# A recurrent residual chain on one core: the RNN's input terms are laid into PSUM by ScalarE, filler products go to TensorE, and the last output block leaves in two halves

**Trace summary.** One profiled execution on the slowest core, in us unless ns is written; L12 is line 12 of the kernel. 1 busy time (PEld: TensorE's weight loads), 2 busy tenths in 40 slices (PEclk: granted clock), 3 DMA queues, 4 the chain that ended last, 5 costly groups with the idle time before them and its releaser, 6 DMA issues.

```text
span 1338.8 us, 57736 instructions
## 1 busy us (share of the span) xinstructions
PE 1252.3 (94%) x23011; PEld 1097.2 (82%) x23011; DVE 1101.9 (82%) x8252; ACT 743.4 (56%) x2920; POOL 0.6 (0%) x6
## 2 busy tenths in 40 slices
PE   9999999999999999999999999999999999986433
PEld 8888888888988898988888888888888888875432
DVE  5888878888888888888878878888887888878775
ACT  4766655656665666664646455554645555553442
POOL 0000000000000000000000000000000000000000
PEclk8999989999999999998999999999999999995555
DMA  5364110010100101010020010100101010020000
GB/s 167 115 213 159 66 66 11 11 55 14 50 11 11 50 19 50 11 43 10 11 96 18 11 64 12 42 18 11 57 11 49 26 36 32 11 65 3 10 3 9
DMA packets 28603, 57.76 MB, mean 43 GB/s; under 512 B 3161, under 2 KB 12973, under 8 KB 27565
## 3 DMA queue, kind: packets, MB, share of 16 engines
q1 hardware_dynamic: 28180, 54.03, 12.1%
q10 hardware_dynamic: 152, 0.04, 0.0%
HBM read 34.67 MB, written 19.40 MB: 40 GB/s over the span
## 4 chain that ended last, share of the span: by engine, by line
PE 78%; DVE 15%; ACT 3%; issue 1%; DVEq 0%; ACTq 0%
PE z_half L656 29%; PE up L656 19%; PE down L656 19%; PE z_rnn L656 7%; PE bulk L656 4%; DVE prod L1356 2%; DVE cell L1362 2%; ACT cell L1051 2%; DVE zs L1350 2%; DVE h_seq L1373 2%; DVE h L1378 2%; DVE o_scaled L1367 1%; DVE h L1374 1%; ACT z_half L1072 1%; DVE rnn_zs L1406 0%
## 5 line engine op out<-in xcount | busy, mean ns | idle before, releaser
L656 PEld LDWEIGHTS z_half<-h,wh 128*128 128x128 f16 x16320 | 450.4, 97 | 175.0 <-DVE h L1378 152.2
L656 PE MATMUL z_half<-h,wh 128*128 128x16 f16 x16320 | 492.0, 170 | 75.5 <-DVE h L1378 73.4
L1051 ACT ACTIVATE cell<-zs 128x32 f32<-128x32 f32 x1020 | 215.6, 230 | 362.1 <-DVE zs L1350 361.1
L656 PE MATMUL up<-x,up_w 128*128 128x256 f32 (+1 forms) x1362 | 320.1, 360 | 0.2 <-ACT hid L1115 0.2
L656 PE MATMUL down<-hid,down_w 128*128 128x256 f32 (+1 forms) x1344 | 316.8, 361 | 0.2 <-ACT y L1105 0.2
L1350 DVE TENSOR_REDUCE zs<-z_half 128x32 f32<-128x64 f32 x1020 | 212.9, 224 | 121.1 <-PE z_half L656 115.0
L1087 ACT ACTIVATE tanh_c<-cell 128x8 f32<-128x8 f32 x1024 | 214.3, 209 | 167.6 <-DVE cell L1362 127.7
L656 PEld LDWEIGHTS up<-x,up_w 128*128 128x128 f32 x1362 | 232.3, 191 | 21.7 <-ACT hid L1115 0.4
L656 PEld LDWEIGHTS down<-hid,down_w 128*128 128x128 f32 x1344 | 228.9, 191 | 21.1 <-issue 0.2
L1356 DVE SCALAR_TENSOR_TENSOR prod<-cell 128x16 f32<-128x16 f32 x1024 | 176.1, 172 | 54.1 <-ACT cell L1051 7.0
L1378 DVE TENSOR_TENSOR h<-h_seq,h 128x8 f16<-128x8 f32 x1024 | 170.5, 167 | 26.7
(11 more groups left out here) (191 smaller groups left out, 699.6 us busy)
## 6 DMA issues: line engine op xcount, KB each, us to landing
expert_out<-y SPq DMA_DIRECT2D x36, 256.0 KB, 2.0
wh<-expert_out SPq DMA_DIRECT2D x28, 256.0 KB, 5.9
x_products<-y SPq DMA_DIRECT2D x12, 512.0 KB, 3.2
xz<-x_products SPq DMA_DIRECT2D x6, 1024.0 KB, 5.0
up_w<-in_L_cond_ew_dram SPq DMA_DIRECT2D x4, 1024.0 KB, 8.5
down_w<-in_L_cond_ew_dram SPq DMA_DIRECT2D x4, 1024.0 KB, 9.6
x_rows<-in_x_dram SPq DMA_DIRECT2D x16, 128.0 KB
wx<-in_L_cond_Wx_dram SPq DMA_DIRECT2D x2, 1024.0 KB, 7.5
```

The costliest lines, as they stand in the source:

```text
L656: return nc.tensor.matmul(out_ap, lhsT, rhs, start=start, stop=stop, skip_group_check=True)
L1051: nc.scalar.activation(cell[:, m, 1:1 + GATES].rearrange("p g b -> p (g b)"), zs[:, m].rearrange("p g b -> p (g b)"), ACT.Tanh, scale=gate ...
```

**Starting point.**

| engine | busy us | share |
|---|---|---|
| TensorE matmul | 1252.3 | 94% |
| VectorE | 1101.9 | 82% |
| ScalarE | 743.4 | 56% |

**Reference program.**

```python
def lstm(x, h0, Wx, Wh, b):            # layers 0 and 3
    xz = einsum('ntd,dk->ntk', x, Wx) + b
    def step(h, c, xz_t):
        ai, af, ao, ag = split(xz_t + h @ Wh, 4, axis=1)
        c = sigmoid(af) * c + sigmoid(ai) * tanh(ag)
        return sigmoid(ao) * tanh(c), c
    ...                                # over the 256 steps
def rnn(x, h0, Wx, Wh, b):             # layer 1
    h = tanh(x_t @ Wx + b + h @ Wh)    # over the 256 steps
def moe(x, cond, ...):                 # layer 2: 4 experts, 2 chosen per sample, and a shared one
    y_e = gelu(x @ w1[e] + b1[e]) @ w2[e] + b2[e]   # width 256 -> 1024 -> 256
    return sum_e weight[b, e] * mask[e, t] * y_e + shared
x = x + lstm(x, cond, L0...)
x = x + rnn(x, cond, L1...)
x = x + moe(x, cond, L2...)
x = x + lstm(x, cond, L3...)
```

**Change tried.**

1. `rnn_lay`: one ScalarE instruction per eight steps writes the scaled x terms of the RNN into its PSUM bank; the identity product, `ident_z` and its making are gone. The rooms of the first phase are counted anew, with the same total in eight units.
2. `fill_gap` puts products whose result nobody reads (256 columns, float32) into four units behind the early products and three into each unit behind the last expert's. More of them (`keep_warm`) stand in the start, from which two other fillers went.
3. At the start the splitting of the RNN's weights moves into the first units of the loop, and a few instructions change their order; the zeroing of four PSUM banks in the middle is spread.
4. The last block's output is formed, transposed, copied and stored in two halves of 16 steps; the last copy is shared by ScalarE and VectorE.

```diff
-            return 2 * (u % LAID == RNN_LAG) + (u % LAID == RNN_LAG + 4) + 2 * (first_h3_at(u) is not None)
+            return (u % RNN_BATCH == 0 and u % LAID != 4) + (first_h3_at(u) is not None)
...
-        ident_z = sb("ident_z", [P, P])
...
+            def store_last(half):
+                t = (BLOCKS - 1) * BLOCK + half * HALF_BLOCK
+                sp.wait_ge(out_ready, BLOCKS + 2 * half)
+                sp.dma_start(out[:, t:t + HALF_BLOCK, :], out_rows[:, half, :]).then_inc(stored, 16)
...
-                    if slot == 0 and c == 0:
-                        pe.wait_ge(act_fill, act_filled(0, RNN_FILL))
-                    elif slot == 0 and c == 1:
-                        pe.wait_ge(act_fill, act_filled(1, RNN_FILL))
-                    elif slot == 0:
-                        pe.wait_ge(xz_loaded, 32 * (c - 1))
-                    out_z = z1[:].rearrange("p (n a b) -> p n a b", a=PARTS, b=B)[:, 0:LAID * HALVES, 0]
-                    mm(out_z, ident_z[:], rnn_xz[:, parity, slot:slot + LAID].rearrange("p t m b -> p (t m) b"),
-                       True, False)
+                    pe.wait_ge(rnn_lay_ready, t // LAID + 1)
...
             first_h_product(0)
             keep_warm()
+            keep_warm()
             first_h_product(1)
             keep_warm()
+            keep_warm()
+            max_row(0)
             first_h_product(2)
-            max_row(0)
+            max_spread(0)
             transposes(0, up_ps)
+            keep_warm()
             first_h_product(3)
-            max_spread(0)
...
+            max_spread(1)
+
+            pe.wait_ge(consts, 2)
+            pe.wait_ge(scales_ready, 1)
+            mm(z1[:].rearrange("p (n c) -> p n c", c=P), zeros[:], zeros[:, None, :].to_broadcast([P, 4, P]), True,
+               True).then_inc(z1_zero, 1)
...
-            pe.wait_ge(xT_ready, 2 * HALVES)
-            for n in range(2):
-                mm(up_ps[:, 0:TOK], ones[:], wh[:, 0, 0:TOK], True, True)
...
+            def fill_gap(u):
+                if u == EARLY_END - 1:
+                    pe.wait_ge(expert_dma[0], 32)
+                    pe.wait_ge(act_fill, act_filled(*LAST_BULK))
+                if EARLY_END - 1 <= u <= EARLY_END + 2:
+                    for i in range((ROOM_FIRST - len(products_in[u]) - 2 * len(early_in[u])) // 2):
+                        mm(bulk0[:, 0:TOK], ones[:], up_w[:, 0, 0, 0:TOK], True, True)
+                if LAST_UNIT < u < UNITS - 1:
+                    for i in range(3):
+                        mm(up_ps[:, 0:TOK], ones[:], up_w[:, 0, 0, 0:TOK], True, True)
+
+            LAST_UNIT = max(evac_unit.values())
...
+            def last_transpose(half, k, bank):
+
+                pe.wait_ge(x3_ready, 2 * BLOCKS - 1 + half * (k + 1))
+                nc.tensor.transpose(bank[:, half * D + k * P:half * D + (k + 1) * P],
+                                    x3_last[:, half, k].rearrange("p b t -> p (b t)"), ident[:]).then_inc(out_ps, 1)
...
+            def rnn_lay(t):
+
+
+                c, slot = divmod(t, BLOCK)
+                if t == 0:
+                    act.wait_ge(z1_zero, 1)
+                    act.wait_ge(scales_ready, 2)
+                else:
+                    act.wait_ge(rnn_zs_ready, t)
+                if slot == 0 and c < 2:
+                    act.wait_ge(act_fill, act_filled(c, RNN_FILL))
+                elif slot == 0:
+                    act.wait_ge(xz_loaded, 32 * (c - 1))
+                source = rnn_xz[:, c % 2, slot:slot + LAID].rearrange("p t m b -> p (t m) b")
+                nc.scalar.activation(z1[:, 0:LAID * COLS * PARTS].rearrange("p (n a b) -> p n a b", a=PARTS, b=B),
+                                     source[:, :, None, :].to_broadcast([P, LAID * HALVES, PARTS, B]), ACT.Identity,
+                                     scale=lay_scale[:, 1:2]).then_inc(rnn_lay_ready, 1)
...
+                if (s + 1 - RNN_LAG) % LAID == 0 and s + 1 - RNN_LAG < T:
+                    rnn_lay(s + 1 - RNN_LAG)
...
+            def take_last(half):
+
+
+                act.wait_ge(out_ps, BLOCKS + 1 + half)
+                if half == 0:
+                    act.wait_ge(stored, 16 * XTILES * (BLOCKS - 1))
+                width = D if half == 0 else P
+                nc.scalar.copy(out_rows[:, half, 0:width], bulk0[:, half * D:half * D + width]).then_inc(out_ready, 1)
...
+            def take_x3_last(half):
+
+                a, b_ = half * HALF_BLOCK, (half + 1) * HALF_BLOCK
+                if half == 0:
+                    dve.wait_ge(out_ps, BLOCKS - 1)
+                    dve.wait_ge(x2_op, combined_before(BLOCKS))
+                dve.wait_ge(h_parts, PARTS * HALVES * (2 * T - BLOCK + b_))
+                for m in range(HALVES):
+                    last = nc.vector.scalar_tensor_tensor(
+                        x3_last[:, half, m], h_seq[:, a:b_, m, :].rearrange("p t b -> p b t"), 1 / H_SCALE,
+                        x2[:, (BLOCKS - 1) % 2, a:b_, m, :].rearrange("p t b -> p b t"), ALU.mult, ALU.add)
+                    if half == 1 or m == HALVES - 1:
+                        last.then_inc(x3_ready, 1)
...
+            dve.wait_ge(out_ps, BLOCKS + 3)
+            dve.wait_ge(stored, 16 * XTILES * (BLOCKS - 1))
+            nc.vector.tensor_copy(out_rows[:, 1, P:D], z1[:, D + P:2 * D]).then_inc(out_ready, 1)
```

More of the change, by code:

```diff
@@ L254, in cond_residual_kernel @@
     act_load = [2 * len(gelu_in[u]) + 2 * len(evac_in[u]) + len(act_fills[u]) + len(xT_in[u]) + 2 * (2 <= u - SECOND < 2 + FILLS)
-                + 1.6 * (0 <= u - L3_STEP - 15 < GATES) for u in range(UNITS)]
+                + 1.6 * (0 <= u - L3_STEP - 16 < GATES) for u in range(UNITS)]
     lays_in = [[] for _ in range(UNITS)]
@@ L379, in cond_residual_kernel @@
         x3 = rnn_xz[:, 0].rearrange("p t h b -> p (t h b)").rearrange("p (h b t) -> p h b t", h=HALVES, b=B)
+        x3_last = rnn_xz[:, 0].rearrange("p t h b -> p (t h b)").rearrange("p (i h b t) -> p i h b t", i=2, h=HALVES, b=B)
         out_rows = rnn_xz[:, 1].rearrange("p t h b -> p (t h b)").rearrange("p (j d) -> p j d", j=XTILES)
@@ L409, in cond_residual_kernel @@
         expert_dma = [sem(f"expert_dma{e}") for e in range(NE)]
-        consts = sem("consts")
+        consts, z1_zero = sem("consts"), sem("z1_zero")
         vec_ps, vec_ready = sem("vec_ps"), sem("vec_ready")
@@ L427, in cond_residual_kernel @@
         fill_stored = [sem(f"fill_stored{i}") for i in range(STORES)]
-        lay_ready = sem("lay_ready")
+        lay_ready, rnn_lay_ready = sem("lay_ready"), sem("rnn_lay_ready")
         z_ready, zs_ready, gates_ready, prod_ready, cell_ready, cell_tanh, h_parts, h_ready = (
@@ L588, in load_xz @@
                 sp.wait_ge(lay_ready, HALVES * (BLOCK // LAID) * (n - 1))
-                sp.wait_ge(rnn_z_ready, BLOCK * (n - 1))
+                sp.wait_ge(rnn_lay_ready, BLOCK // LAID * (n - 1) + 1)
                 sp.dma_start(xz[:, n % 2].rearrange("p m t g b -> p (m t g b)"),
@@ L641, in _ @@
                     store(n - 1)
+                if slot == HALF_BLOCK + 6 and n == BLOCKS - 1:
+                    store_last(0)
                 if slot == LOAD_SLOT and n + 1 < BLOCKS:
@@ L646, in _ @@
                     load_expert(n + 1, E)
-            store(BLOCKS - 1)
+            store_last(1)
             sp.wait_ge(stored, 16 * XTILES * BLOCKS)
@@ L855, in _ @@
                     max_row(1)
+                if fill == 2:
                     transposes(1, up_ps)
-                if fill == 2:
-                    max_spread(1)
+            max_spread(1)
[3 more added lines that the diff above has]
+               True).then_inc(z1_zero, 1)
             pe.wait_ge(w1_in, 32)
@@ L879, in early_products @@
                         pe.wait_ge(act_fill, act_filled(0, RNN_FILL))
+                    elif r == 0 and item == 1:
+                        pe.wait_ge(scales_ready, 2)
                     if kind == "x":
@@ L889, in early_products @@
                         x_product(early_bank(n, fill), fill, r, tokens, fill_ps)
+            LAST_BULK = [item for n, item in enumerate(early_order) if n % EARLY_BANKS == 0][-1]
+            def fill_gap(u):
[9 more added lines that the diff above has]
+            LAST_UNIT = max(evac_unit.values())
             def mod_products():
@@ L912, in logits_of_sums, with zero_bank @@
                         mm(logits, last_sums[:, n, k * B:(k + 1) * B], span_w[:, w, k], False, False)
+            def zero_bank(fill):
+                pe.wait_ge(consts, 2)
+                pe.wait_ge(zs_ready, HALVES * z_before(T))
+                mm(start_banks[fill][:].rearrange("p (n c) -> p n c", c=P), zeros[:],
+                   zeros[:, None, :].to_broadcast([P, 4, P]), True, True)
             for s in range(T + RNN_LAG):
@@ L921, in _ @@
                     if r[2] == 0:
-                        mm(up_ps[:, 0:TOK], ones[:], wh[:, 0, 0:TOK], True, True)
-                        pe.wait_ge(w1_split, 1)
+                        pe.wait_ge(w1_split, 2)
```

(89 more changed lines are left out.)

**Effect.** Faster: a run takes 0.5% less time than it did.

The kernel after takes 1330.43 us, the median of seven runs (1327.52 to 1332.98), beside 1338.38 us for the kernel before (seven runs, 1330.40 to 1342.78). The ratio is 0.995, with a 95% interval from 0.9928 to 0.9972. The change makes the kernel faster by 8.0 us in these medians, within a large spread of single executions. The ratio is not that of the two medians; by the ratio it would be 6.7 us.

What follows compares the result with a forecast made beforehand. The prediction took TensorE to bound the kernel almost everywhere. It summed 4 (first phase) + 2 (fillers) + 1.5 (start) + 0 (tail) + 1 (end) = 8.5 us saved, so 1333 us, with a range from 1326 to 1340 us.

Steps and rivals of the forecast that it cites:

- The identity product's removal gives 4 us: First phase: 32 identity products at 0.22 us each leave TensorE, 7 us in all, counted as 4 us saved.
- the room that was assumed: First phase: ScalarE, 56% busy, has room for one more instruction in eight steps.
- Fillers where the early products end save 2 us: Around 160 to 200 us: TensorE idles a little and the clock falls; fillers there save about 2 us.
- The start gives 1.5 us: Start, 10 to 20 us at half clock: warm products and the RNN's split moved into the loop give 1 to 2 us.
- The tail comes out even: After the last expert: fillers gain 2 us in 40 steps and lose 2.5 us in eight, about even.
- The bare units: Tail steps without x products: 2.52 us falls to 2.47 us, 0.05 us each in 40 steps, 2 us.
- The eight units with x products: Tail steps with two x products plus fillers: 3.0 us each against an estimated 2.7 us before, a loss of 2.5 us.
- The end gives 1 us: End of the kernel: two transposes instead of four and a shared copy save about 1 us.
- The way to the other side: Rival: clock still falls; ten steps at 3.6 us cost 11 us, giving 1344 us; chance of slower by over 0.2%: 0.08.

Runs made afterwards that it cites:

- a second comparison: The kernel after itself, unchanged, timed once more beside the kernel before: 1331.61 us against 1336.38 us, ratio 0.9973.

**Why the prediction was right, and where its steps were wrong.**

The forecast was 8.5 us less than the 1341.12 us known then, so 1333 us. The kernel took 1330.43 us, 8.0 us less than the 1338.38 us that the kernel before took in seven runs. Time and direction hold, but that the total came so close is in part luck. In the traces three terms fell short of the forecast by 7.7 us together (the first phase up to unit 232 by 2.4, the start by 2.8, the tail by 2.5), and three gains that were not in the sum or too small in it made up for 7.1 us (units 232 to 240 by 3.6, the end by 2.3, layer 3 by 1.2).

**The main cause.** The kernel is faster because the first phase is shorter and the last block's output ends sooner, and what the fillers cost in the tail takes about a third of this back. From one trace to the other, units 8 to 232 give 3.6 us and the end gives 3.3 us; layer 3 beside the experts gives another 1.2 us, and 0.5 us of that came when only the count of products in units 226 to 233 was changed in the kernel before; the tail loses 2.5 us and the first eight units 0.7 us. With the identity product put back alone, units 8 to 240 took 3.7 us longer, all of it behind unit 56; with the last output in one piece, the end took 2.8 us longer; without the tail's fillers, the part behind the last expert took 3.1 us less. Without the three stretches where the clock falls in some executions and not in others (the start up to the first unit, units 56 to 64, units 232 to 240) the two traces differ by 4.2 us; a second comparison gave 4.8 us (1331.61 us beside 1336.38). The rest of the first comparison's 8 us is of the kind that comes and goes. Two more stretches come and go: units 1 to 8 took 18.20 and 19.32 us in two executions of the kernel after, and units 255 to 257 took 17.47 us there and 19.10 us with the last output in one piece. What gives the rest of the 1.2 us in layer 3 was not tried.

**"The identity product's removal gives 4 us": right in its size.** It was priced at half of a wide product, 0.22 us in eight units, times 32, less some. Putting it back cost 0.12 to 0.23 us in nearly every eight units from 64 to 240, 3.7 us in units 8 to 240. Against the kernel before only 1.8 us of that is seen in units 64 to 232 (424.25 to 422.45 us), as the kernel with the new rooms and the old product took 425.74 us there, 1.5 us more than before. Units 8 to 56 gave 1.05 us, and there putting the product back changed nothing. How the rooms are spread over the units went unpriced, and it was not tried alone, so whether it costs the 1.5 us and gives the 1.05 us stays open. ScalarE had the room that was assumed: its 0.46 us instruction delayed nothing that the stretches show.

**"Fillers where the early products end save 2 us": too high.** The stretch went from 22.13 to 21.37 us. The step that failed is the cost of the fillers themselves in this gap, which was put at nothing. The clock did hold at 1.00 there in four of the five traces with fillers, and it fell in both traces without them. But the first filler waits until ScalarE has emptied the bank that it writes, and the next step's products stand behind it. The kernel after:

```profile
174.10 1.11 PE L665 MATMUL down<-x,w 128*128 128x256 f32 x4
176.32 0.67 PE L665 MATMUL bulk<-up_w,ones 128*128 128x256 f32 x2 [1.10 <-ACT y L1219]
176.82 0.95 PE L665 MATMUL z_half<-h,wh 128*128 128x16 f16 x32
```

That unit takes 3.93 us and not 2.47, so 1.5 us of the saving went into this wait; a filler into a free bank was not tried. The old kernel, with only its count of products in units 226 to 233 changed, ran the stretch at 21.03 us with no filler, although its clock fell (0.89 from 175 to 180 us, 0.77 from 180 to 185). The kernel with the output in one piece had both the wait and the fall (0.66 from 180 to 185 us) and took 22.58 us.

**"The start gives 1.5 us": wrong.** It lost 0.6 us up to the first unit and 0.7 us in the eight behind it. The extra warm products did not hold the clock (0.55 from 10 to 15 us, 0.50 from 15 to 20), and at that clock they took, with a product for the weight scale that was moved forward, TensorE's time ahead of the first x transposes, so that ScalarE began its copy of x at 15.12 us and not at 12.83. The RNN's split, moved behind the first unit, stands between the gates of units 1 and 2 on ScalarE; the timeline of the kernel after shows it:

```profile
31.08 0.43 ACT L1093 ACTIVATE cell<-zs 128x32 f32<-128x32 f32 x2 [0.15 <-DVE zs L1429]
31.75 0.50 ACT L1147 ACTIVATE tanh_c<-cell 128x8 f32<-128x8 f32 x2 [0.24 <-DVE cell L1441]
32.15 1.32 ACT L1258 ACTIVATE w<-w,up_scale 128x512 f16<-128x512 f32 x2
33.38 0.46 ACT L1140 ACTIVATE z_rnn<-rnn_xz,lay_scale 128x256 f32<-128x256 f32 x1
33.78 0.67 ACT L1114 ACTIVATE z_half<-xz,lay_scale 128x512 f32<-128x512 f32 x1
34.48 0.36 ACT L1093 ACTIVATE cell<-zs 128x32 f32<-128x32 f32 x2
```

That unit takes 3.40 us and not 2.47. In other executions of the new start the clock did hold, and unit 1 came at 25.7 to 26.3 us; in neither profiled execution of the old start did it. Whether the new start makes this likelier stays open. The mean clocks of single executions hint at it: 7 of 19 executions of the kernel after show 0.996 or more (1327.4 to 1329.6 us; the traced one among them kept its clock in the start), and 5 of 50 of the kernel before show 0.950 or more (1330.8 to 1333.8 us), but none of those five was traced. If so, part of the 4.8 us is the start's.

**"The tail comes out even": wrong, it lost 2.5 us.** The bare units went as forecast, from 2.52 to 2.47 us each, about 2 us in 40 of them. A unit with x products and fillers takes 3.05 us, where 3.0 was forecast. Two steps failed. The eight units with x products had taken 20.9 us before and not 21.6, as the clock had come back after four of them (2.75 us each, then 2.47), and take 24.4 now: they lose 3.5 us and not 2.5. And the first fillers came two units after the last expert product, when the clock had just fallen: three of them ran for 2.91 us, and that one unit took 3.58 us, 1.1 us more than its neighbours, which was not priced at all. Without any fillers behind the last expert the same part of the kernel took 3.1 us less.

Why full clock is worth so little there is read from the chain: 24 of the gates' products take 0.82 us at half clock and 0.77 us beside fillers at full clock. Products of 16 columns do not take half the time at twice the clock; 32 of them take 0.85 us in the steady stretch, 27 ns each. The Trainium skill, TensorE: Matmul & The Clock Gate, in "Wait — 56ns, not 53.3ns?", states that start to start never drops below about 25 ns, however small the product; the steady stretch's 27 ns agree.

**"The end gives 1 us": too low, it gave 3.3 us.** Transposes and copy were priced: the store is issued 3.0 us behind the last gates' tanh and was issued 4.1 us behind it, 1.1 us sooner. The store was not priced: one store of 128 KB ends 3.0 us after its issue, two took 5.2 us. In the kernel before (tanh at 1329.47 us, span 1338.8 us) the two were issued here:

```profile
1333.57 1.11 SPq L629 DMA_DIRECT2D out_dram<-rnn_xz  x2
```

**Not foreseen: units 232 to 240, 3.6 us.** In the profiled execution of the kernel before, TensorE idled 0.25 and 0.43 us in two units with layer 3's first h products, and the clock was 0.50 from 615 to 624 us. The new count of these units' products fills that time, and with this count alone in the kernel before the fall was gone from the trace. Yet the median did not move (1336.24 beside 1336.38 us), and 45 of 50 other executions of the kernel before had a higher mean clock than the profiled one. So the fall accounts for most of the difference between the two profiles in this stretch, and not for the typical time; that the idle times caused it is not shown.

**The way to the other side** (fillers at half clock, 3.6 us a unit) happened in one unit, at 3.58 us, and not again.

**What to carry to other kernels.**

Fillers that keep the clock up pay only where the products that follow get much faster by it: price one unit with fillers and one without at both clock levels, count the units of each kind, and leave the fillers out of units that have other wide products. Check what the first filler itself waits for: one that waits for its bank holds up the step behind it in TensorE's program, 1.5 us here. Start them in the very unit in which the real work ends, since one that comes after the clock's fall runs at half speed itself. Behind the last step of a recurrence, price the store from its issue to the end; halving it was worth twice what the shorter work ahead of it was (2.2 us and 1.1 us). When single executions differ by as much as the change is worth, compare by stretches between marks that repeat, and believe the pieces that come back.

**What the runs showed of the hardware.**

- In the kernel before TensorE's clock fell to 0.50 at about 614 us, although TensorE had idled only 0.25 us and 0.43 us in the 12 us before (3.00, 2.75, 3.00 and 2.57 us busy in the four windows of 3 us from 600 to 612). From 40 to 100 us of the same execution it idled 1.4 us and the clock stayed at 1.00. In the tail with fillers, with 4.75 of 5 us busy from 1205 to 1210, it stayed at 1.00 from 1200 to 1320 us.
- The same program has the clock fall in its start in some executions and not in others, which moves the first unit by some 5 us: 26.28 and 31.08 us for the kernel after. The Trainium skill, TensorE: Matmul & The Clock Gate, in "What's actually happening", says that the warm-up at the start of a kernel differs from one run to the next. These traces show another difference: the granted clock is 1.00 from the first product on in both executions, and in one of them it falls at about 10 us, with TensorE busy in all of the two microseconds ahead.
- Apart from such places, eight units of this chain of four engines repeat within 0.03 us from one execution to the next, so that effects of 0.1 us in 20 us can be read from single traces.
